# Twelve head inputs in buffers of their own, six tiles' q and k first, the weight product in one stretch, and three fp32 transposes a pair of tiles in place of five

**Profiler page.** One profiled execution on the slowest core, in us unless ns is written; L12 is line 12 of the kernel. 1 busy time (PEld: TensorE's weight loads), 2 busy tenths in 40 slices (PEclk: granted clock), 3 DMA queues, 4 the chain that ended last, 5 costly groups with the idle time before them and its releaser, 6 DMA issues.

```text
span 575.3 us, 10598 instructions; the slowest of 8 cores (563.8 to 575.3 us)
## 1 busy us (share of the span) xinstructions
PE 521.9 (91%) x2824; PEld 239.5 (42%) x2824; DVE 386.7 (67%) x734; ACT 308.3 (54%) x544; POOL 250.6 (44%) x202
## 2 busy tenths in 40 slices
PE   0479789798999999999999999999999997899996
PEld 0234334353444444444444444444444443344442
DVE  1525675677778787888777777777777556546534
ACT  1232443434466767666766565656666656556521
POOL 5210104560355544444444445555555445487232
PEclk9969899798999999999999999999999999899999
DMA  7999597232434544444445554445333333353331
GB/s 150 216 209 194 124 193 195 82 111 81 139 112 140 149 128 122 137 141 143 143 117 147 148 148 148 147 144 150 113 110 111 111 111 111 110 147 148 128 130 73
DMA packets 25566, 78.49 MB, mean 136 GB/s; under 512 B 7074, under 2 KB 7202, under 8 KB 24740
## 3 DMA queue, kind: packets, MB, share of 16 engines
q1 hardware_dynamic: 22196, 62.60, 34.5%
q0 software_dynamic: 3312, 15.21, 13.5%
HBM read 70.33 MB, written 16.91 MB: 152 GB/s over the span
## 4 chain that ended last, share of the span: by engine, by line
PE 69%; DVE 9%; DMA 8%; issue 7%; ACT 4%; POOL 1%; DVEq 1%; ACTq 0%; SPq 0%; POOLq 0%
PE bank L336 24%; PE bank L415 20%; PE bank L432 12%; DMA xb<-x 4%; PE bank L392 3%; DMA pzs<-bkc 2%; DMA pzb<-pzs 2%; DVE pt L821 2%; PE bank L328 2%; PE bank L459 2%; DVE area L887 2%; PE bank L437 2%; PE bank L452 1%; PE bank L366 1%; PE bank L469 1%
## 5 line engine op out<-in xcount | busy, mean ns | idle before, releaser
L261 POOL TENSOR_TENSOR area<-area 128x1024 f32<-128x1024 f32 x31 | 73.1, 2358 | 201.6 <-DVE area L767 201.6
L432 PE MATMUL bank<-wb_h,xnt_h 128*128 128x512 bf16 x512 | 120.9, 379 | 0.0
L415 PE MATMUL bank<-wvo_h,xnt_h 128*128 128x512 bf16 x512 | 118.8, 385 | 0.3
L288 POOL TENSOR_TENSOR pzb<-pzb,bkc 128x1024 f32<-128x1024 f32 x32 | 75.3, 2355 | 13.3 <-DMA pzb<-pzs 13.3
L415 PEld LDWEIGHTS bank<-wvo_h,xnt_h 128*128 128x128 bf16 x512 | 50.2, 99 | 58.1 <-issue 6.1
L432 PEld LDWEIGHTS bank<-wb_h,xnt_h 128*128 128x128 bf16 x512 | 48.4, 98 | 55.3
L336 PE MATMUL bank<-wq_h,xnt_h 128*128 128x512 bf16 x256 | 65.0, 400 | 4.9 <-DVE area L887 4.9
L291 POOL TENSOR_SCALAR_AFFINE_SELECT pzb<-pzb 128x1024 f32<-128x1024 f32 x32 | 64.4, 2013 | 6.2 <-POOL pzb L288 6.2
L887 DVE TENSOR_TENSOR area<-bank,bbc 128x512 f32<-128x512 f32 x64 | 42.6, 683 | 32.0 <-PE bank L437 31.1
L336 PE MATMUL bank<-wk_h,xnt_h 128*128 128x512 bf16 x256 | 62.2, 389 | 0.0
L336 PE MATMUL bank<-wal_h,xnt_h 128*128 128x512 bf16 x256 | 60.5, 379 | 0.0
(11 more groups left out here) (112 smaller groups left out, 710.3 us busy)
## 6 DMA issues: line engine op xcount, KB each, us to landing
pzb<-pzs SPq DMA_DIRECT2D x32, 512.0 KB, 3.9
area<-x SPq DMA_DIRECT2D x32, 512.0 KB, 3.4
out<-area SPq DMA_DIRECT2D x31, 512.0 KB, 6.0
xb<-x SPq DMA_DIRECT2D x21, 512.0 KB, 5.6
xb<-x POOLq DMA_DIRECT2D x11, 512.0 KB, 10.9
wv_h<-wv POOLq DMA_DIRECT2D x2, 1024.0 KB, 18.2
wo_h<-wo POOLq DMA_DIRECT2D x2, 1024.0 KB, 17.5
wb_h<-wb POOLq DMA_DIRECT2D x2, 1024.0 KB, 13.0
```

Source lines behind the costliest of these rows:

```text
L261: e.tensor_tensor(xr(j), xr(j), tb(j), op=ALU.add).then_inc(s_o, 1)
L288: e.tensor_tensor(t, t, bkc[:, b:b + 8].unsqueeze(1).to_broadcast([128, 128, H]), op=ALU.add).then_inc(s_arg, 1)
L415: ins = e.matmul(bank[4 + hf][:], xnt(j, kk), wvo_h[:, co:co + 512], start=(kk == 0), stop=(kk == KCH - 1))
L432: e.matmul(bank[6 + hf][:], xnt(j, kk), wb_h[:, co:co + 512], start=(kk == 0), stop=False)
```

**Timings so far.**

| What | Value |
|---|---|
| time, median of three | 574.31 us |
| the profiled execution's own time | 576.84 us |
| its span on the slowest core | 575.3 us |
| spans of the eight cores | 563.8 to 575.3 us |
| TensorE busy | 521.9 us (91%) |
| VectorE busy | 386.7 us (67%) |
| ScalarE busy | 308.3 us (54%) |
| GpSimd busy | 250.6 us (44%) |

**Reference program.**

```python
xn = layernorm(x)                              # [16, 2048, 1024], no gain, no bias
q, k  = xn @ W_q.T, xn @ W_k.T                 # 512 each: 8 heads x 64
b     = (q * k).sum(-1) / 8                    # per head
alpha = xn @ W_alpha_w.T + W_alpha_b
a     = -softplus(alpha).sum(-1)               # per head, the log decay
v     = xn @ W_v.T
# per head: ln_t = logaddexp(a_t + ln_{t-1}, b_t),
#           state_t = exp(a_t) * state_{t-1} + exp(b_t) * v_t   (kept as log and sign)
y     = sum over heads of state_t / exp(ln_t)
s     = y @ W_o.T
g     = xn @ base_w.T + base_b + 2 * lora(xn, softmax(xn @ router_w.T + router_b))
out   = x + s * silu(g)
```

**Change tried.**

- Twelve inputs are loaded into places of their own: three in `xb` from SyncE's queue, three in `pzb`, three in the work area, and three in `xb` again. GpSimd's queue takes x3 to x5 after wq, then wk, wal, x6 to x11, and then wv, wo and wb, each released by a step of the head.
- `HEAD` is 6 in place of 4. Alternate banks, and `q_sb` as a second place for softplus, are used in the head.
- The product is computed in one stretch of 128 matmuls at stage 9. `vo` waits for `s_lg` of tile 9; its copies out stand behind `w_exp` on ScalarE and behind the gates' work on VectorE.
- The two inputs of `ab_rows` share one tile (one transpose, then two copies out of PSUM); the tile `eet` is written into rows 64 to 103 of `bmp` (so `back` has two transposes in place of three).
- `gates_out` moves on VectorE from the odd stage to the end of the even one before it, ahead of `decays`.

```diff
-HEAD = 4
+HEAD = 6
...
+        def xbuf(i):
+            if 3 <= i < 6:
+                return pzb[:, (i - 3) * D:(i - 2) * D]
+            if 6 <= i < 9:
+                return area[:, (i - 3) * D:(i - 2) * D]
+            return xb[:, (i % 3) * D:(i % 3 + 1) * D]
...
-        NXH = 11
...
             def load_x(i):
                 s, r = rows(i)
-                if i >= 3:
-                    e.wait_ge(s_xn, i - 2)
-                e.dma_start(xb[:, (i % 3) * D:(i % 3 + 1) * D], dx[s, r, :]).then_inc(s_xhead[i % 3], 16)
-
-            load_x(0)
+                if i >= 9:
+                    e.wait_ge(s_xn, i - 8)
+                e.dma_start(xbuf(i), dx[s, r, :]).then_inc(s_xhead[i], 16)
+
             load_w("wq", dwq, wq_h, 0)
             load_w("wq", dwq, wq_h, 1)
...
+            for i in range(3, HEAD):
+                load_x(i)
             load_w("wk", dwk, wk_h, 0)
             load_w("wk", dwk, wk_h, 1)
...
+            for i in range(HEAD, NXH):
+                load_x(i)
+
+            e.wait_ge(s_qsb, 1)
             load_w("wv", dwv, wv_h, 0)
-            load_x(6)
             load_w("wv", dwv, wv_h, 1)
+            e.wait_ge(s_qsb, HEAD)
+            load_w("wo", dwo, wo_h, 0)
+            load_w("wo", dwo, wo_h, 1)
+            e.wait_ge(s_prod, HEAD)
+            load_w("wb", dwb, wb_h, 0)
+            load_w("wb", dwb, wb_h, 1)
...
 # TensorE
                 bo = (p % 2) * 128
-                e.transpose(bank[2][:, 128:256], bq2[:, bo:bo + 128], idf[:])
-                e.wait_ge(s_av, 2 * p + 2)
-                e.transpose(bank[2][:, 0:128], av2[:], idf[:]).then_inc(s_abT, 1)
+                e.transpose(bank[2][:, 256:384], ab2[:, bo:bo + 128], idf[:]).then_inc(s_abT, 1)
...
+                e.wait_ge(s_ee, p + 1)
                 e.transpose(bank[2][:, 0:128], bmp[:], idf[:])
-                e.wait_ge(s_ee, p + 1)
-                e.transpose(bank[2][:, 128:256], eet[:], idf[:])
                 e.wait_ge(s_pz, p + 1)
-                e.transpose(bank[2][:, 256:384], pz[:], idf[:]).then_inc(s_bk, 1)
+                e.transpose(bank[2][:, 128:256], pz[:], idf[:]).then_inc(s_bk, 1)
...
-                for kb in vo_blocks(st)[0:1]:
-                    vo(kb)
...
+                if st == L - 1:
+                    for kb in range(KCH):
+                        vo(kb)
...
 # VectorE
-                if st % 2 == 1 and 0 <= (st - 5) // 2 < NP:
-                    gates_out((st - 5) // 2)
...
+                if st % 2 == 0 and 0 <= st // 2 - 2 < NP:
+                    gates_out(st // 2 - 2)
                 if st % 2 == 0 and 0 <= st // 2 - 1 < NP:
                     decays(st // 2 - 1)
...
-                e.tensor_copy(absb[:], bank[2][0:40, 0:256]).then_inc(s_ab, 1)
-                e.wait_ge(s_ab, p + 1)
+                e.tensor_copy(absb[:, 0:128], bank[2][0:40, 256:384]).then_inc(s_ab, 1)
+                e.tensor_copy(absb[:, 128:256], bank[2][64:104, 256:384]).then_inc(s_ab, 1)
+                e.wait_ge(s_ab, 2 * p + 1)
...
 # SyncE
+            for i in range(3):
+                e.dma_start(xbuf(i), dx[rows(i)[0], rows(i)[1], :]).then_inc(s_xhead[i], 16)
             e.dma_start(srm, drml).then_inc(s_rmd, 16)
...
             wait_w(e, "wv", 1)
             e.dma_start(slb[0:64, :], dlb).then_inc(s_lbd, 16)
```

More of the change, by code:

```diff
@@ L30, in build_nc @@
     RW = L
+    NXH = 12
     nc = bass.Bass("TRN2", target_bir_lowering=False)
@@ L91, in build_nc @@
         area = sb("area", [128, 7 * D])
-        av2 = sb("av2", [128, 128])
-        bq2 = sb("bq2", [128, 256])
+        ab2 = sb("ab2", [128, 256])
         absb = sb("absb", [40, 256])
@@ L100, in build_nc @@
         bmp = sb("bmp", [128, 128])
-        eet = sb("eet", [128, 128])
         pz = sb("pz", [128, 128])
@@ L133, in build_nc @@
         slb = area[:, 6 * D:7 * D]
-        srm = area[:, 2 * D:2 * D + 128]
+        srm = wstf[:, 0:128]
+        def xbuf(i):
[4 more added lines that the diff above has]
+            return xb[:, (i % 3) * D:(i % 3 + 1) * D]
         def qs(i):
@@ L146, in al_bank, with al, rm_bank @@
         def al_bank(i):
-            return bank[0] if i == 0 else bank[5]
+            return bank[4] if i < HEAD and i % 2 == 0 else bank[5]
+        def al(i):
+            return q_sb if i < HEAD and i % 2 == 1 else al_sb
         def xT_bank(i):
-            return B1h if i < HEAD and i % 2 == 1 else B3h
+            return B1h if i < L and i % 2 == 1 else B3h
+        def rm_bank(i):
+            return bank[0] if i < L else bank[3]
         def xnt(i, k):
@@ L154, in xnt @@
             return xnt_h[:, o:o + 128]
-        s_const = sem("const")
+        s_const, s_tab = sem("const"), sem("tables")
         s_w = {w: [sem(f"{w}{i}_dma") for i in range(2)] for w in ("wq", "wk", "wal", "wv", "wo", "wb")}
@@ L164, in build_nc @@
         s_xin = [sem(f"xin{i}") for i in range(3)]
-        s_xhead = [sem(f"xhead{i}") for i in range(3)]
+        s_xhead = [sem(f"xhead{i}") for i in range(NXH)]
         s_bns, s_mv, s_var, s_lnv = sem("bnstats"), sem("meanvar"), sem("var_eps"), sem("lnvar")
@@ L190, in build_nc @@
         s_st, s_ncf, s_nch = sem("state_psum"), sem("ncf"), sem("nch")
-        NXH = 11
         def wait_x(e, i):
             if i < NXH:
-                e.wait_ge(s_xhead[i % 3], 16 * (i // 3 + 1))
+                e.wait_ge(s_xhead[i], 16)
             else:
-                e.wait_ge(s_xin[i % 3], 16 * (i // 3 + 1 - (NXH - i % 3 + 2) // 3))
+                e.wait_ge(s_xin[i % 3], 16 * (i // 3 - NXH // 3 + 1))
         def wait_w(e, name, half):
             e.wait_ge(s_w[name][half], 16)
-        NCONST = 15
-        def vo_blocks(st):
-            return (2 * (st - L + 4), 2 * (st - L + 4) + 1) if L - 4 <= st < L else ()
+        NCONST = 14
         def pool_prog(e):
@@ L218, in load_x @@
                 s, r = rows(i)
-                if i >= 3:
-                    e.wait_ge(s_xn, i - 2)
-                e.dma_start(xb[:, (i % 3) * D:(i % 3 + 1) * D], dx[s, r, :]).then_inc(s_xhead[i % 3], 16)
-            load_x(0)
+                if i >= 9:
+                    e.wait_ge(s_xn, i - 8)
+                e.dma_start(xbuf(i), dx[s, r, :]).then_inc(s_xhead[i], 16)
+            e.memset(sg[:], 1.0).then_inc(s_const, 1)
             load_w("wq", dwq, wq_h, 0)
             load_w("wq", dwq, wq_h, 1)
-            load_x(1)
             e.memset(idf[:], 0.0).then_inc(s_const, 1)
-            e.wait_ge(s_const, 1)
+            e.wait_ge(s_const, 2)
             e.affine_select(out=idf[:], in_=idf[:], compare_op=ALU.not_equal, fill=1.0, base=0,
                             pattern=[[-1, 128]], channel_multiplier=1).then_inc(s_const, 1)
-            e.wait_ge(s_const, 2)
+            e.wait_ge(s_const, 3)
             e.tensor_copy(idh[:], idf[:]).then_inc(s_const, 1)
             e.memset(rbx[:], 0.0).then_inc(s_const, 1)
-            load_x(2)
+            for i in range(3, HEAD):
+                load_x(i)
             load_w("wk", dwk, wk_h, 0)
@@ L238, in pool_prog @@
             e.memset(wab_h[:], 0.0).then_inc(s_const, 1)
-            e.memset(av2[:], 0.0).then_inc(s_const, 1)
-            e.memset(bq2[:], 0.0).then_inc(s_const, 1)
-            load_x(3)
+            e.memset(ab2[:], 0.0).then_inc(s_const, 1)
             load_w("wal", dwal, wal_h, 0)
+            load_w("wal", dwal, wal_h, 1)
             e.memset(bmp[:], 0.0).then_inc(s_const, 1)
-            e.memset(eet[:], 0.0).then_inc(s_const, 1)
             e.memset(pz[:], 0.0).then_inc(s_const, 1)
@@ L249, in pool_prog @@
             e.memset(ncsf[:], 0.0).then_inc(s_const, 1)
-            load_x(4)
-            load_w("wal", dwal, wal_h, 1)
-            load_x(5)
+            for i in range(HEAD, NXH):
+                load_x(i)
+            e.wait_ge(s_qsb, 1)
             load_w("wv", dwv, wv_h, 0)
-            load_x(6)
             load_w("wv", dwv, wv_h, 1)
+            e.wait_ge(s_qsb, HEAD)
[4 more added lines that the diff above has]
+            load_w("wb", dwb, wb_h, 1)
             def out_add(j):
@@ L295, in pool_prog @@
                 i, j = st, st - L
[L296 to L301, removed]
                 if 0 <= j - 1 < NS - 1:
@@ L320, in xT @@
                 if i == 0:
-                    e.wait_ge(s_const, 3)
-                if i > HEAD:
+                    e.wait_ge(s_const, 4)
+                if i > L + 1:
                     e.wait_ge(s_lg, i - 1)
                 elif i >= 2:
-                    e.wait_ge(s_xnt, i - 1)
+                    e.wait_ge(s_xnt, i - 1 if i <= L else i)
                 for k in range(KCH):
@@ L341, in q @@
                 e.wait_ge(s_xnt, i + 1)
-                if 2 <= i < HEAD + 2:
-                    e.wait_ge(s_qsb, min(i, HEAD + 1) - 1 if i < HEAD else i)
+                if 2 <= i <= L:
+                    e.wait_ge(s_qsb, i - 1 if i < HEAD else i)
                 if i - L >= 1:
@@ L361, in alpha @@
                 else:
-                    e.wait_ge(s_eal, i)
```

(131 more changed lines are left out.)

**Effect.** The edit cost 2.8% of the run time.

The changed kernel takes 590.36 us (590.15 to 591.74) beside 574.54 us for the kernel before: a ratio of 1.0275, 95% interval 1.0249 to 1.0301. It is 2.75% slower, and the forecast was 568 us. The profiled execution took 590.25 us. Executions in which the cores of a die show a lower granted clock than the others, and which take some per cent longer, are left out of every time and ratio in this document.

A forecast was written before the change was run, and what follows sets the result against it. TensorE was taken to bound the kernel, full but for short waits from stage 10 at 146.4 us. Stage 10 beginning 5 to 8 us earlier, with the transposes' 3.5 us given back, made 574.3 - 6 = 568 us, range 555 to 578 us.

The forecast's parts named there:

- Inputs earlier, worth 5 to 8 us: Head: inputs brought ahead of weights save 5 to 8 us from the first projections; stage 10 begins that much before 146.4 us.
- The first exponential at about 95 us, with TensorE idle until then: Head: the exponentials come at about 95 us, and TensorE idles until then because the product no longer fills the wait.
- SyncE's first transfer leave at 63 to 66 us: Head: SyncE sends the first transfer only when wv is there, behind twelve inputs, wq, wk and wal, estimated at 63 to 66 us.
- The product from some 108 to 139 us: Head: the weights' product, taken out of stages 6 to 8, runs from some 108 us to 139 us, ahead of stage 10.
- The way to a loss that the prediction named: Head: transfers land as late as before, unfilled wait grows 10 us, product ends at 150 us; 579 us (slower by over 0.5%: 0.18).
- The removed transposes, 3.5 us won and 3.5 us given back: Steady part: two transposes of 0.11 us fewer in 16 pairs win 3.5 us; copies ahead of VectorE's bias addition lose it.

**Why the prediction was wrong.**

The main cause of the measured 2.75% is the place of the weights' product. The change gathers it into one stretch at stage 9, and TensorE then idles in waits that product blocks had filled. With the product spread over stages 6 to 9 again, in the banks that this needs, and everything else of the change kept, the kernel took 575.15 us beside 575.61 us before (ratio 0.9996); with the stretch alone put into the kernel before, 591.88 us (1.0289). The whole change gave 1.0275. Shown both ways, one part makes all of the loss. What the runs do not separate is the gathering from the late place: a stretch ahead of the waits was not tried.

- **Inputs earlier, worth 5 to 8 us: right for the slowest core, which sets the time.** With the product spread, stage 10 begins at 139.05 us in place of 146.40 us, 7.4 us earlier. TensorE waits 1.19 us for tile 4 where it waited 3.59 us. Over the eight cores, though, stage 10 begins at 134.1 to 139.1 us there (median 136.9 us) and began at 134.0 to 146.4 us before (median 138.1 us): the new head brings the late cores forward and the others hardly. No run tried the inputs alone.
- **The first exponential at about 95 us, with TensorE idle until then: right, in part by luck.** It came at 95.95 us. The prediction had SyncE's first transfer leave at 63 to 66 us, when wv is there, an estimate without its working; it left at 63.3 us, but the loads that wait for wv had gone at 56.1 us. What it waited for was VectorE's copy (`bkc`), done at 63.26 us.
- **The product from some 108 to 139 us: this is the step that failed.** It ran from 127.18 to 156.5 us. I gave 13 us to what lies between the first exponential and the product, the stages 8 and 9; it took 127.18 - 95.95 = 31.2 us, of which TensorE was busy for 16.9 us and idle for 14.4 us. So the work alone is longer than the 13 us, and the waits, put at nothing, are as long again. Behind the first exponential ScalarE does the decays of the pair and only then copies tile 8's transposes (at 103.12 us), so q of tile 8 starts at 104.38 us. In all TensorE waits 9.29, 2.40, 2.91 and then 6.79 us, the last for the logits of tile 9, whose bank the product takes: 21.4 us, near all of the 21.6 us of idle time between 88.5 and 127.2 us. In the kernel before, product blocks stood beside the waits from stage 7 to the product's end, and TensorE's idle waits there were 4.92 us at most.
- **The clock was left out.** From 88.5 to 127.2 us, where TensorE is idle for 21.6 of 38.7 us, the granted clock is 0.74 on average (0.50, the lower level of 1.2 GHz, from 100 to 110 us), and the eight matmuls of q that take 1.89 us elsewhere take 3.57 us at 104.38 us. The product's 128 matmuls themselves took 29.5 us, less than the 31 us that I had given them.
- **The way to a loss that the prediction named, 579 us by transfers as late as before and an unfilled wait grown by 10 us: right in kind, too small in size,** and the lateness is not what decided it. On the slowest core the exponential was 3.9 us earlier than before (95.95 against 99.83 us), and the kernel still lost: a wait that came earlier with nothing beside it cost more than a later one that was filled. On five of the eight cores before it had come at 88.0 to 91.4 us; against those it was late.
- **The removed transposes, 3.5 us won and 3.5 us given back: near in size, for a wrong reason.** A pair of stages takes 30.36 us against 30.15 us, though two transposes of 0.11 us each left it; the wait for VectorE's bias addition grew from 0.42 to 0.84 us. I blamed the copy of the gates; with that copy put back into the odd stage the pair stayed at 30.36 us and the kernel at 590.66 us (1.0262). The traces show VectorE's scan ending with GpSimd's mask, whatever stands ahead of it (last section). That explains why the copy costs nothing, but not the growth, since the scan ended with the mask before the change too. From the end of the scan to the bias addition VectorE takes 2.41 us where it took 2.11 us, which is 0.30 of the 0.42 us; which edit does that, no run shows.

Where the 7.4 us of the version with the product spread went again: in stage 10 TensorE waits 2.49 us for `bkc`; the first `u` starts at 148.22 us against 152.74 us, and so 4.5 us are left. That `u` ran 5.04 us against 3.61 us, at a lower clock (0.71), and at the `back` of stage 11 the lead is 2.6 us (164.34 against 166.95 us). The next ten pairs give back 1.9 us more. Its span is 574.2 us beside 575.3 us.

How far the load order adds to this: holding the load of wb back until the first transfers were in, with the product still in one stretch, brought the ratio to 1.0143 (583.72 us). That wb's load lengthens the wait is shown by it; how much would be left with wo held as well was not tried.

**What to carry to other kernels.**

Work that depends on little, like a product of weights, is worth most beside the longest wait of the head; before moving it out of there, look in the timeline at what TensorE does during each wait while the blocks are still spread. The time from a late release to the next stretch is not the sum of TensorE's work: here 16.9 us of work took 31.2 us, because ScalarE and VectorE only then started their own in-order lists, and at a clock that was 0.50 for part of it. A transpose taken away gave nothing here, in stages at whose end TensorE waits for another engine. And read more cores than the slowest: in the kernel before it began stage 10 at 146.4 us, where the median core began it at 138.1 us.

**What the runs showed of the hardware that was not expected.**

A VectorE scan ends with GpSimd's mask. The scan `pt` takes 0.41 us in the head, and 0.41 to 0.42 us in the steady pairs where no mask runs beside it. In the other pairs it is longer and ends 0.19 to 0.20 us after the mask in each of three kernels, whatever VectorE did before it. GpSimd's mask and VectorE's scan (start, duration), first the kernel before:

```profile
276.91 1.99 POOL L291 TENSOR_SCALAR_AFFINE_SELECT pzb<-pzb 128x1024 f32<-128x1024 f32 x1 [0.19 <-POOL pzb L288]
...
278.05 1.05 DVE L821 TENSOR_TENSOR_SCAN pt<-absb 40x128 f32<-40x128 f32 x1
```

The kernel after:

```profile
318.62 1.99 POOL L304 TENSOR_SCALAR_AFFINE_SELECT pzb<-pzb 128x1024 f32<-128x1024 f32 x1 [0.19 <-POOL pzb L301]
...
319.93 0.88 DVE L843 TENSOR_TENSOR_SCAN pt<-absb 40x128 f32<-40x128 f32 x1
```

The kernel after with the gates' copy in the odd stage:

```profile
318.04 1.99 POOL L304 TENSOR_SCALAR_AFFINE_SELECT pzb<-pzb 128x1024 f32<-128x1024 f32 x1 [0.19 <-POOL pzb L301]
...
319.08 1.14 DVE L843 TENSOR_TENSOR_SCAN pt<-absb 40x128 f32<-40x128 f32 x1
```

The mask ends at 278.90, 320.61 and 320.03 us, the scan at 279.10, 320.81 and 320.22 us. Taking 0.28 us out ahead of the scan only made the scan longer (1.14 against 0.88 us). In the head of the changed kernel VectorE's `pz`, 0.28 us elsewhere, took 1.34 us from 99.34 us on and ended 0.06 us after a mask, and TensorE's wait of 2.40 us was for it. This is read from the traces; no run took the mask away. The Trainium skill, "SBUF — State Buffer", section "SBUF: two separate sides", says that a GpSimd operation that reads SBUF and a VectorE operation with two SBUF inputs exclude each other for a whole instruction; the ends in these three traces agree.

A transfer of 4 KB (`pzs`) took 21.5 us with wo and wb loading beside it, and 8.0 us, by the issue of the one that waits for it, with wb held back. In the kernel before it took 14.0 us on the slowest core. Measured by that issue, it took 13.8 to 14.4 us on three cores, which began stage 10 at 144.2 to 146.4 us, and 5.8 to 7.7 us on the other five, which began it at 134.0 to 139.6 us. In the changed kernel it took 20.0 to 22.0 us on all eight.

One cause beside the weight loads was not tested: SyncE's own queue. In the changed kernel the load of `bb` (512 KB) leaves it at 57.3 us, 6 us ahead of the transfer, and lands at 78.2 us; with wb held `bb` landed at 70.8 us, 0.4 us before the issue that waits for the transfer; in the kernel before it was in at 62.3 us, before the transfer left. The Trainium skill, "DMA: Bandwidth & Descriptors", section "Queues, rings and completion order", says that each DMA engine goes round between its queues a packet at a time. The transfer landed at 85.2 us, about when the DMA share fell (0.45 in 80 to 90 us, after 1.04 in 70 to 80 us); whether the wait came from the loads in GpSimd's queue or from `bb` in its own, no run here shows.
